# Order of loads, gate rows and scatters in the front stage of an AdaLN, retention and MoE kernel

### What is the reference?

```python
mod = (silu(c) @ wmod).reshape(16, 6, 1, 128)
sa, ca, ga, sb, cb, gb = (mod[:, i] for i in range(6))
ga, gb = sign(ga) * max(abs(ga), 0.25), sign(gb) * max(abs(gb), 0.25)
h = layernorm(x) * (1 + ca) + sa
x = x + ga * retention(h)          # h + reads(h) @ W_read.T, causal with decay, 2 heads of 64
h = layernorm(x) * (1 + cb) + sb
logits = h @ router_w.T            # top 2 of 8 experts, softmax over the two
y = gelu(h @ w1[e].T + b1[e]) @ w2[e].T + b2[e]
x = x + gb * sum(prob[e] * y[e])
```

### Which lines change?

All four x buffers are filled at the start (x loads 1 to 3 ahead of w1). In SyncE's loop the gate rows are loaded two rounds later than before and the records and blanks one round later; the first round's wait for GpSimd's constants stands ahead of the loop. VectorE makes the routing key ahead of the first layer norm's shift. GpSimd scatters the four tiles of a batch in one round, three ahead of the second layer norm's deviation and one behind it, where before two of them were left to the round after.

```diff
--- before.py
+++ after.py
@@ -335,32 +335,31 @@
                 for dst, src in ((ww_sb, w_write), (wr_sb, w_read), (rw_sb, router_w)):
                     sp.dma_start(dst[:], src).then_inc(s_small, 16)
                 sp.dma_start(b1_sb[:], b1.rearrange("e (a f) -> (e a) f", a=HALVES)).then_inc(s_small, 16)
-                load_x(1)
+                for n in range(1, XR):
+                    load_x(n)
                 for q in range(4):
                     es = slice(4 * q, 4 * q + 4)
                     sp.dma_start(w1_raw[:, es, :],
                                  w1.rearrange("e (a f) h -> f (e a) h", a=HALVES)[:, es, :]).then_inc(w1_loaded, 16)
                 sp.wait_ge(gate_rows_copied, 1)
                 sp.dma_start(gates_dram.rearrange("j b d -> (j b) d"), gate_rows_all[:]).then_inc(gate_rows_stored, 16)
-                sp.wait_ge(gate_rows_stored, 16)
-                load_gates(0)
-                load_x(2)
                 for q in range(4):
                     es = slice(2 * q, 2 * q + 2)
                     sp.dma_start(w2_raw[:, es, :], w2.rearrange("e h f -> h e f")[:, es, :]).then_inc(w2_loaded, 16)
                 sp.dma_start(b2_rows[:], b2.partition_broadcast(P)).then_inc(b2_loaded, 16)
-                for n in range(1, B):
+                sp.wait_ge(gate_rows_stored, 16)
+                sp.wait_ge(s_pool, 6)
+                for n in range(2, B + 2):
                     if n + 2 < B:
                         load_x(n + 2)
-                    load_gates(n)
-                    if n == 1:
-                        sp.wait_ge(s_pool, 6)
+                    load_gates(n - 2)
+                    if n == 2:
                         sp.wait_ge(weights_copied, 4)
                         sp.wait_ge(small_ready, 1)
-                    for p in range(2 * n - 2, min(2 * n, NP)):
-                        store_record(p)
-                    if n <= HP:
-                        make_blanks(n - 1)
+                    if n < HP + 2:
+                        for p in (2 * n - 4, 2 * n - 3):
+                            store_record(p)
+                        make_blanks(n - 2)
                 sp.dma_start(region[DUMP:DUMP + P, :], blank[:]).then_inc(blanked, 16)
 
                 def load_records(i):
@@ -988,10 +987,10 @@
                         route_index(e)
                         route_float(e)
                         route_order(e)
+                    if e is not None:
+                        route_key(e)
                     if s + 1 < B:
                         shift_of(s + 1, 0)
-                    if e is not None:
-                        route_key(e)
                     if a is not None:
                         scale_queries(a)
                         scale_keys(a)
@@ -1206,18 +1205,16 @@
                 nc.gpsimd.memset(steps_of[:, 3, NP - 1:NP], 0.0).then_inc(s_pool, 1)
                 triangle()
 
-                for s in range(B + 5):
-                    b, f, g = three(s - 1), three(s - 4), three(s - 5)
+                for s in range(B + 4):
+                    b, f = three(s - 1), three(s - 4)
                     if s + 1 < B:
                         inverse_deviation(s + 1, 0)
-                    if g is not None:
-                        scatter(g, (2, 3))
                     if f is not None:
-                        scatter(f, (0,))
+                        scatter(f, (0, 1, 2))
                     if b is not None:
                         inverse_deviation(b, 1)
                     if f is not None:
-                        scatter(f, (1,))
+                        scatter(f, (3,))
                     if b is not None:
                         name_tokens(b)
```

### What did one profiled run look like?

How to read it: one execution, slowest core, us unless ns; L and a number is a source line. 1 busy time by engine, 2 the same in 40 slices (tenths; PEclk the granted TensorE clock), 3 DMA queues, 4 the chain that set the end, 5 groups by cost and what they waited for, 6 DMA issues and landing times.

```text
span 442.4 us, 11406 instructions
## 1 busy us (share of the span) xinstructions
PE 368.5 (83%) x3197; PEld 346.7 (78%) x3197; DVE 295.1 (67%) x1358; ACT 262.8 (59%) x818; POOL 251.5 (57%) x375
## 2 busy tenths in 40 slices
PE   7836998996887987878558799999999999999960
PEld 6635888886776876767448699999999999999960
DVE  4416289987676678768661187777777777777860
ACT  7605488885565766565541376666666666666630
POOL 6202034665454466546673067777687687777871
PEclk9985799999899699899959899999999999999995
DMA  6062498365556667446785878988889898889200
GB/s 191 6 173 63 126 165 177 132 203 147 138 161 198 196 199 169 143 130 201 173 339 199 264 238 253 279 252 265 276 275 278 254 286 262 281 262 288 80 2 0
DMA packets 66605, 85.44 MB, mean 193 GB/s; under 512 B 8008, under 2 KB 50320, under 8 KB 66544
## 3 DMA queue, kind: packets, MB, share of 16 engines
q1 hardware_dynamic: 59536, 66.87, 54.3%
q0 software_dynamic: 7008, 17.84, 11.2%
HBM read 53.68 MB, written 31.85 MB: 193 GB/s over the span
## 4 chain that ended last, share of the span: by engine, by line
PE 42%; DMA 27%; issue 7%; DVE 6%; POOL 6%; ACT 5%; SPq 5%; POOLq 0%; DVEq 0%; ACTq 0%
PE bank L591 14%; PE bank L600 13%; DMA x_in<-in_L_attn_out 12%; DMA region<-rows,slots 7%; DMA blk<-region 7%; POOL region L1147 4%; PE bank L584 3%; ACT g L787 2%; DVE stats L807 2%; SPq L328 2%; PE bank L404 2%; PE bank L468 2%; PE bank L421 2%; PE bank L462 1%; PE bank L477 1%
## 5 line engine op out<-in xcount | busy, mean ns | idle before, releaser
L1236 POOL DMA_INDIRECT out<-o_b,blk x91 | 91.9, 1010 | 36.0 <-issue 31.6
L787 ACT ACTIVATE g<-bank,rec 128x128 f32<-128x128 f32 x364 | 103.3, 375 | 1.6 <-PE bank L600 1.6
L591 PE MATMUL bank<-ht,rec 128*128 128x128 f32 x728 | 97.9, 278 | 2.4 <-ACT g L787 1.4
L600 PE MATMUL bank<-w2t,g 128*128 (+1 forms) x728 | 96.1, 275 | 0.2 <-DVE y_b L1097 0.2
L591 PEld LDWEIGHTS bank<-ht,rec 128*128 128x128 f32 x728 | 89.6, 194 | 3.3 <-issue 2.0
L600 PEld LDWEIGHTS bank<-w2t,g 128*128 128x128 f32 x728 | 88.6, 192 | 0.4 <-issue 0.4
L1147 POOL DMA_INDIRECT region<-rows,slots x64 | 65.3, 1020 | 16.5 <-issue 15.9
L780 ACT ACTIVATE ht<-bank 128x128 f32<-128x128 f32 x91 | 25.2, 277 | 72.0 <-PE bank L584 71.4
L1133 POOL TENSOR_SCALAR var_eps<-moments 128x4 f32<-128x4 f32 x32 | 7.5, 235 | 100.1 <-DVE moments L821 99.8
L1092 DVE SCALAR_TENSOR_TENSOR y_b<-bank,blk,u_b 128x128 f32<-128x128 f32 x91 | 31.9, 350 | 40.4 <-DVE u_b L1081 25.2
L1227 POOL TENSOR_TENSOR f_b<-y_b,blk 128x128 f32<-128x128 f32 x91 | 42.1, 463 | 25.5 <-DVE y_b L1097 23.0
(11 more groups left out here) (169 smaller groups left out, 684.7 us busy)
## 6 DMA issues: line engine op xcount, KB each, us to landing
rec<-records SPq DMA_DIRECT2D x91, 258.0 KB, 4.0
blk<-region SPq DMA_DIRECT2D x91, 194.0 KB, 3.8
records<-w1b SPq DMA_DIRECT2D x56, 129.0 KB, 8.2
region<-blank SPq DMA_DIRECT2D x29, 194.0 KB
x_in<-in_L_attn_out SPq DMA_DIRECT2D x16, 256.0 KB, 10.2
rows<-gate_rows_dram SPq DMA_DIRECT2D x16, 256.0 KB, 8.7
w_raw<-in_L_ffn_w SPq DMA_DIRECT2D x8, 256.0 KB, 5.9
out<-o_b,blk POOLq DMA_INDIRECT x91
```

The lines of the kernel that those rows point to most:

```text
L591: last = mm(bank[1 + i % 2][:, j * P:(j + 1) * P], rec[:, i % CR, column(j):column(j) + P], ht[:, i % 2, :], start=True, stop=True)
L600: last = mm(bank[3 + i % 2][:, (j // 2) * P:(j // 2 + 1) * P], g[:, i % 2, j, :], w, start=(j % 2 == 0), stop=(j % 2 == 1))
L787: activation(g[:, i % 2, j, :], bank[1 + i % 2][:, j * P:(j + 1) * P], ACT.Gelu, bias=rec[:, i % CR, bias(j):bias(j) + 1]).then_inc(g_read ...
L1236: nc.gpsimd.indirect_dma_start(out_rows, bass.IndirectOffsetOnAxis(blk[:, i % BR, TOKEN:TOKEN + 1].bitcast(U32), 0), o_b[:, i % OR, :], No ...
```

### How long did it take before?

| what | value |
|---|---|
| time before, median of 3 runs | 438.57 us (435.55 to 440.52) |
| the profiled execution's own time | 444.44 us |
| its span | 442.4 us |
| TensorE matmul busy | 368.5 us (83%) |
| VectorE busy | 295.1 us (67%) |
| ScalarE busy | 262.8 us (59%) |
| GpSimd busy | 251.5 us (57%) |
| first block's first expert matmul in the chain that ended last | at 244.51 us |

### What was predicted before the run?

It took a loop of transfers, not an engine, to bound the front stage: 438.6 - 35.5 (x waits) - 2 (scatters) = 401 us, plus 3 us for replacement waits. Predicted 404 us, 8 in 10 between 396 and 417.

### Faster or slower?

Faster: a run takes 6.7% less time than it did.

The kernel after takes 409.88 us (median of 4 runs, 407.2 to 411.43); the kernel before, in the same comparison, 439.54 us. The ratio is 0.9328, with a 95% interval from 0.9238 to 0.9418. The profiled execution of after took 408.81 us, its span is 406.7 us (before: 444.44 and 442.4 us). Two of the kernels of the experiments, the gate rows late alone and the gate rows late with the scatters in one round, had one slow run each, some 2% longer than their others, which their medians leave out.

A forecast was written before the change was run, and what follows sets the result against it.

The forecast's parts named there:

- The loop of transfers bounds the front stage: Front stage, SyncE: gate-row load waits for scatters five batches back, next x load behind it; scatter lands 7.65 us, x 10.32.
- The 9.90 us that the prediction expected of a freed round: Front stage: a round with all its scatters and no such wait takes 9.90 us, a waiting one 13.20 us.
- Nearly all of the 35.5 us comes back: Front stage, VectorE: first operation of a round waits for x ten times, 35.5 us in all; nearly all should return.
- the 3 us put on for waits in x's place: Added to the 401 us sum: 3 us for waits that take x's place.
- the stage of expert blocks, put at no change: Expert blocks were forecast to stay as they are.
- x loads 2 and 3 at the very start as a part of the gain: Start of front stage: x loads 2 and 3 move to the very start, on the path; third x load issued at 20.87 us.
- Two scatters fewer at the end, some 2 us: End of front stage: about two scatters fewer are left, 0.96 us each, some 2 us.
- The way to the other side, full queues that make x land later: Front stage rival: shorter rounds only fill the queues, x lands as much later, time stays 438 us; within 1% given 0.04.
- Key ahead of the shift fills a wait, records a round later: Front stage: key fills a wait of a few tenths; last gate row, records and blanks move a round, ending ahead of scatters.

### Why was the prediction right, and which steps were mis-sized?

The main cause is the wait of the gate-row load for scatters of five batches earlier, which stood ahead of the next x load in SyncE's order. With the gate rows loaded two rounds later, and nothing else changed, the kernel took 411.60 us, a ratio of 0.9398 to the kernel before; with all of the change but that, it took 424.27 us (0.9652); the whole change took 409.88 us (0.9328).

**The loop of transfers bounds the front stage: right.** The prediction read it from the chain, in which a scatter's landing, the gate load's issue, the x load's landing and the next scatter followed each other. One such turn took 25.9 us and spanned two rounds, which is the 12.9 us that a round took. With the gate rows late alone the rounds fell to 9.9 us but for three of 10.1 to 11.7 us, and with the whole change VectorE's waits for x fell from 35.5 us to 1.4 us. In the kernel before SyncE waited 92.2 us for scatters at the gate-row load (line, releaser, us in total, times, longest):

```profile
SPq L317 <- DMA region<-rows,slots: 92.2, 10, 11.5
```

On where such a wait happens the Trainium skill says in "DMA: Bandwidth & Descriptors", section "Anatomy of one DMA — SWDGE (gpsimd) path", that DMA engines do not wait on semaphores: the wait happens on the issuing sequencer before dispatch. By that rule a wait holds back everything that the same engine would issue later, and the trace agrees: the next x load was issued 3.4 us behind the gate-row load that had waited (155.87 and 152.45 us).

One part of the turn the prediction did not size: the gate-row load's own transfer. In that turn of before it was issued at 152.45 us and took 8.3 us to land, and x, issued behind it at 155.87 us, landed at 166.2 us. Transfers of before from 152 to 167 us, in 40 slices (busy tenths of the 16 DMA engines, and GB/s):

```profile
DMA  7410111111111110112899999999999999763113
GB/s 273 161 72 33 44 41 41 34 46 37 35 45 45 38 66 8 44 45 66 133 183 245 371 357 353 363 367 390 329 342 376 406 325 212 235 242 149 41 40 40
```

From 153 to some 159 us the queues moved about 40 GB/s, so that the first 3 us of x's 10.32 us of landing lie in the shadow of that load. The slow load alone does not make the loop: with late gate rows such loads still stood ahead of x round after round, and all rounds but three took 9.9 us. What a gate-row load that lands faster would have given, with its wait left in place, was not tried.

The 9.90 us that the prediction expected of a freed round came from a round with only 8.25 us of VectorE work, as the last x was already in. The run bears the figure out for full rounds: 9.23 us of VectorE work, 9.90 us.

**Nearly all of the 35.5 us comes back: right in the trace, mis-sized in the sum.** 34.1 us of these waits went, and the profiled span shrank by 35.7 us, but the medians by 29.7 us. The forecast of 404 us took waits read from an execution of 444.44 us off a median of 438.57 us, 5.9 us lower. The same sum from that execution's own time is 444.44 - 35.5 - 2 + 3 = 409.9 us, where 409.88 us was measured. That this difference is the whole of the gap is arithmetic and not shown by a run. Two figures bear on it: 444.44 us is longer than every timed run of the kernel before (435.17 to 442.63 us), and with x loads 2 and 3 early and all else as before the loop was still there but took 12.4 us a round and not 12.9 us, which may also come from that edit. The agreement to a tenth is partly luck: the 3 us put on for waits in x's place came out as 1.9 us (33.6 us of the 35.5 us were saved up to the last residual; 1.4 us of the rest is x itself), and the stage of expert blocks, put at no change, gave 0.7 us; the profiled execution of after took 408.81 us.

**x loads 2 and 3 at the very start as a part of the gain: right alone, not needed beside the late gate rows.** Alone they do bring the start back (time 425.82 us, the residual addition of batch 1 at 41.00 us in place of 53.09 us). But late gate rows bring most of it back as well, at 43.14 us. VectorE's 11.1 us of waiting was less for the late issue of x load 2 than for the gate rows ahead of it in the queue: behind them it took 10.2 us to land, without them 2.6 us, and VectorE then waited 3.2 us for it. Both edits remove the same wait, so their gains do not add.

**Two scatters fewer at the end, some 2 us, as all that the regrouped scatters give: the end was right, the step missed the rest.** The stretch from the last residual to the last scatter's start fell by 1.5 us. But the change without this part took 414.96 us, about 5 us more (0.9517 against 0.9328, with intervals apart): once x no longer holds VectorE, its residual addition waits for the scatters that free a row buffer, 5.8 us in three waits, and four scatters in one round end that. On top of late gate rows alone the same part moved the ratio from 0.9398 to 0.9334, with overlapping intervals, so what it is worth depends on what runs beside it.

**The way to the other side, full queues that make x land later: half of it happened.** Rounds of 9.9 us moved up to 232 GB/s, SyncE's issue of a round's four record stores rose from the 2 to 3.3 us of waiting rounds to 8.3 us, once 10.9 us, and one x load took 13.9 us to land. VectorE stood 1.1 us for that load, since x goes out more than a round ahead of its use. Fuller queues may also be a part of why regrouped scatters alone gave so little (431.46 us): their turn spans three rounds, but its landings grew from 7.65 and 10.32 us to 11.07 and 11.90 us. That the growth comes from fuller queues is argued, not shown; there the last scatter also goes out behind three others of its batch.

**Key ahead of the shift fills a wait, records a round later: seen in the waits, not in the time.** VectorE's waits ahead of the shift, for the inverse deviation from GpSimd, were 10.8 us in 16 waits in the kernel before and 7.5 us in five in the kernel after; with late gate rows and regrouped scatters alone, the key at its old place, they were 12.3 us in 17. But that kernel took 410.92 us, a ratio that can't be told from that of the whole change, and rounds without a wait for transfers are 9.93 us in either: in the kernel after the chain that ended last is TensorE's from 42 to 82 us. Without the regrouped scatters, early x, the key and the late records together even cost something: added to late gate rows alone, they took the time from 411.60 to 414.96 us (ratio 0.9398, interval 0.9365 to 0.943, against 0.9517, 0.9464 to 0.957), and the residual's waits for scatters from 2.9 to 5.8 us. Which of the three does that, and what the key alone is worth, was not tried.

### What carries over to other kernels?

When one engine issues transfers in program order, look for a load that waits for something late and ask what stands behind it. Read the turn of the loop from the chain of waits and divide by the rounds it spans: the load with the late wait can be moved back by rounds until the turn no longer sets the round. Here moving anything else alone gave less (0.9712 and 0.9873 against 0.9398). Once that wait is gone, the next ring of buffers can show its own, as the row buffers did here, and waits read from one execution belong with that execution's time.

### What was not expected of the hardware?

A gate-row load moves 256 KB and reads the same 512 bytes of DRAM for every piece that it writes. While it headed the queue, the 16 DMA engines were busy about two tenths of the time at some 40 GB/s, and it took 9.2 us to land, and no less than 8.2 us in any round of the kernel before; an x load, also 256 KB in pieces of 512 bytes but from different addresses, landed in 2.6 us when it headed the queue, at 97 to 348 GB/s in those slices, in part from the weight loads behind it. The transfers queued behind such a load are held too: four weight loads took SyncE 6.5 us to issue behind it and 2.0 us without it. The single pieces are not what is slow. In the kernel after a gate-row load moved nearly alone from 29 to 33.5 us, 362 packets at a DMA share of 0.168; an estimate from these numbers is 33 ns for a packet, with 2.7 of them moving at a time. For the x load that headed the queue (21.4 to 22.3 us, 492 packets at a share of 0.99, a few of them of the weights) it is 29 ns, with nearly 16 at a time. So too few pieces move at once. That fits a load that is split over few of the engines, but the trace does not name a packet's engine, and neither another split nor another source address was tried.
